# Local attention and its gated MLP: the attention outputs move to VectorE's odd units, a row copy moves by one unit, and the gated residual moves to the next turn

### What is the reference?

```python
def _layer(x, wqkv, qs, ksc, wo, lg, lb, w1, b1, w2, b2):      # run twice (DEPTH = 2)
    b, n, _ = x.shape
    h = shift_token(x)
    q, k, v = jnp.split(h @ wqkv, 3, axis=-1)                  # 8 heads of 64
    ...
    q = l2norm(q) * qs
    k = l2norm(k) * ksc
    q, k = rotary_xpos(q, k)
    o = local_attention(q, k, v)                               # window 64, looks one window back
    o = o.transpose(0, 2, 1, 3).reshape(b, n, INNER)
    x = x + o @ wo
    h = shift_token(x)
    mu = h.mean(-1, keepdims=True)
    var = h.var(-1, keepdims=True)
    h = (h - mu) / jnp.sqrt(var + 1e-05) * lg + lb
    h = h @ w1 + b1
    a, g = jnp.split(h, 2, axis=-1)
    h = a * jax.nn.gelu(g, approximate=False)
    x = x + h @ w2 + b2
    return x
...
x = x + _layernorm(_L2_ffn_ref(_layernorm(x, axis=-1), ...), axis=-1)
```

### What was edited?

Three things move; no operation is added or dropped. In the attention, `front_second` of a lane goes from unit 1 of each half turn to unit 2, and `outputs` of a tile goes from the even unit after the tile (before the end of that unit) to the odd unit after it, where it stands behind `parts`; the outputs left from the last turn go from unit 0 to unit 1. In the MLP of depth 1, the residual of a turn's rows is added one turn later, between the row statistics and the wait for the output, where it used to close the turn; turn 1 is taken out of the loop for that.

```diff
@@ attention, VectorE, turn(i, more, last), in unit u
-                        if u % HALF_U == 1 and more:
+                        if u % HALF_U == 2 and more:
                             front_second(i + 1, 1 - lane)
                         if u % HALF_U == 0:
                             normed(i, 1 - lane, 1)
...
                             normed(ahead, lane, 0)
                         elif lane == 1 or more:
                             parts(ahead, lane, u % HALF_U // 2)
-                        if u % 2 == 0 and u >= 2:
-                            outputs(u // 2 - 1)
+                        if u % 2 == 1 and u >= 3:
+                            outputs((u - 3) // 2)
                         if u % 2 == 1 and u >= 5:
                             add_y((u - 5) // 2, False)
                         if last is not None:
                             outputs_left, add_y_left = finish(i, more, last)
-                            if u == 0:
+                            if u == 1:
                                 outputs_left(3)
@@ gated MLP, VectorE
-                def turn(i, before, more):
+                def turn(i, before, two_before, more):
                     if before is not None:
                         gate(before, GLU - 1)
                     if more:
                         front_stats(i + 1)
+                    if last and two_before is not None:
+                        S.back_residual(eng, chain, two_before, 0, S.r[0])
                     if before is not None:
                         eng.wait_ge(y_in_psum, before + 1)
                     gate(i, 0)
...
                     gate(i, 1)
-                    if before is not None and last:
-                        S.back_residual(eng, chain, before, 0, S.r[0])
                     chain.restart()
...
-                turn(0, None, True)
-                with eng.Fori(1, S.turns - 1) as i:
-                    turn(i, i - 1, True)
-                turn(S.turns - 1, S.turns - 2, False)
+                turn(0, None, None, True)
+                turn(1, 0, None, True)
+                with eng.Fori(2, S.turns - 1) as i:
+                    turn(i, i - 1, i - 2, True)
+                turn(S.turns - 1, S.turns - 2, S.turns - 3, False)
                 gate(S.turns - 1, GLU - 1)
+                if last:
+                    S.back_residual(eng, chain, S.turns - 2, 0, S.r[0])
                 add_out(S.turns - 1)
```

### Where does the old version spend its time?

How to read it: one execution, slowest core, us unless ns; L and a number is a source line. 1 busy time by engine, 2 the same in 40 slices (tenths; PEclk the granted TensorE clock), 3 DMA queues, 4 the chain that set the end, 5 groups by cost and what they waited for, 6 DMA issues and landing times. The chain is left out here.

```text
span 9207.4 us, 154697 instructions
## 1 busy us (share of the span) xinstructions
PE 7964.2 (86%) x54570; PEld 5669.1 (62%) x54586; DVE 6579.6 (71%) x13012; ACT 5609.1 (61%) x9939; POOL 1519.8 (17%) x1289
## 2 busy tenths in 40 slices
PE   6777886999898888888879998588888888879998
PEld 5666665777675444445457776466665666657666
DVE  7999998677566999999933323777755666567776
ACT  6777776777544888877724443255543555427775
POOL 0000000000121010010001111244431343210002
PEclk9888888999999999999989999799999999989999
DMA  1000000000000222222210000000000000000000
GB/s 31 0 0 0 0 0 3 1 0 0 10 0 17 76 75 75 75 83 81 86 60 0 0 0 2 7 0 0 0 4 7 0 0 0 4 8 1 0 0 21
DMA packets 54627, 167.31 MB, mean 18 GB/s; under 512 B 8074, under 2 KB 31200, under 8 KB 37728
## 3 DMA queue, kind: packets, MB, share of 16 engines
q1 hardware_dynamic: 54496, 165.56, 5.0%
HBM read 157.13 MB, written 8.42 MB: 18 GB/s over the span
## 5 line engine op out<-in xcount | busy, mean ns | idle before, releaser
L1973 ACT ACTIVATE l1a_bond<-l1a_bond,l1a_pos 128x512 f32<-128x512 f32 x1024 | 655.8, 718 | 139.2 <-DVE l1a_bond L1704 138.3
L857 ACT ACTIVATE l1f_hT<-l1f_pH,l1f_b 128x512 f32<-128x512 f32 x512 | 351.9, 687 | 503.8 <-PE l1f_pH L776 495.5
L395 DVE TENSOR_TENSOR_SCAN l0a_state<-l0a_decay,l0a_drive 128x1024 f32<-128x1024 f32 x256 | 584.1, 2282 | 34.0 <-ACT l0a_decay L581 34.0
L1704 DVE TENSOR_TENSOR l1a_bond<-l1a_a_bond,l1a_b_bond_in 128x2048 f32<-128x2048 f32 x256 | 584.8, 2284 | 22.6 <-DVE l1a_prod L1665 12.7
L2480 POOL TENSOR_TENSOR l2t_inv<-l2t_n,minus_half 128x16 f32<-128x16 f32 x128 | 420.1, 3282 | 1032.5 <-DVE l2t_n L2385 1032.3
L711 DVE SCALAR_TENSOR_TENSOR l1f_r<-l1f_pY,l1f_gates,l1f_r 128x128 f32<-128x128 f32 x512 | 144.1, 344 | 622.9 <-PE l1f_pY L784 622.9
L1708 DVE TENSOR_TENSOR l1a_dmg<-l1a_a_dmg,l1a_b_dmg 128x2048 f32<-128x2048 f32 x256 | 584.7, 2284 | 0.0
L1792 PEld LDWEIGHTS l1a_p<-l1a_prod,ident 128*128 128x128 f32 x4096 | 473.6, 193 | 161.9 <-DVE l1a_prod L1665 125.5
L494 PE MATMUL l0a_pY<-l0a_prod,ident 128*128 128x256 f32 x2048 | 565.8, 426 | 1.1 <-DVE l0a_prod L400 1.1
L1792 PE MATMUL l1a_p<-l1a_prod,ident 128*128 128x128 f32 x4096 | 491.4, 279 | 70.0 <-DVE l1a_prod L1665 65.6
L575 ACT ACTIVATE l0a_dta<-l0a_dt,l0a_floor,l0a_a_neg 128x255 f32<-128x255 f32 x1024 | 528.4, 590 | 3.6 <-DVEq L352 3.6
(11 more groups left out here) (475 smaller groups left out, 19380.2 us busy)
## 6 DMA issues: line engine op xcount, KB each, us to landing
l1a_window<-val_rows SPq DMA_DIRECT2D x128, 1024.0 KB, 4.6
val_rows<-l1a_val SPq DMA_DIRECT2D x32, 128.0 KB, 1.9
out<-rows SPq DMA_DIRECT2D x1, 4096.0 KB, 15.9
l1f_w<-L_ffn_W SPq DMA_DIRECT2D x1, 2048.0 KB
l2t_wqkv<-L_ffn_wqkv SPq DMA_DIRECT2D x2, 768.0 KB, 4.2
l0a_w_conv<-L_attn_conv_w SPq DMA_DIRECT2D x1, 1024.0 KB, 4.9
l0a_pick<-bc_pick SPq DMA_DIRECT2D x1, 1024.0 KB, 6.9
l0f_w<-L_ffn_w SPq DMA_DIRECT2D x1, 1024.0 KB, 6.6
```

Source lines behind the costliest of these rows:

```text
L395: chain.link(eng.tensor_tensor_scan(out=state[k][:, :, :].rearrange("p g s -> p (g s)"), data0=decay[k][:, :, :].rearrange("p g s -> p (g ...
L1704: eng.tensor_tensor(bond[b % RING][:, :, :, :], windows_of(a_bond, b), b_bond_in[:, half, :, :].unsqueeze(1).to_broadcast([P, BATCH, SEQS, ...
L1973: ins = eng.activation(bond[b % RING][:, j, :, :], bond[b % RING][:, j, :, :], ACT.Gelu, bias=pos[:, k:k + 1])
```

### What were the times without the change?

| | before |
|---|---|
| median of 3 runs | 9210.93 us (9210.85 to 9214.4) |
| profiled execution, its own time | 9209.01 us |
| its span | 9207.4 us, mean granted TensorE clock 0.945 |
| busy: PE, PEld, DVE, ACT, POOL | 86%, 62%, 71%, 61%, 17% |
| stretch 6000 to 6880 us, attention of depth 0 | PE 769.04, DVE 603.38, ACT 482.43, POOL 389.74 us busy of 880, clock 0.99 |
| stretch 7150 to 8000 us, attention of depth 1 | PE 748.88, DVE 558.01, ACT 473.94, POOL 330.94 us busy of 850, clock 0.99 |
| stretch 6910 to 7090 us, MLP of depth 0 | PE 158.04, DVE 93.99 us busy of 180, clock 0.98 |
| stretch 8049 to 8250 us, MLP of depth 1 | PE 158.78, DVE 139.04 us busy of 201, clock 0.97 |

### What was expected?

It expected TensorE to become the limit in the MLP of depth 1, and TensorE and ScalarE to wait for each other in the attention. 21 us saved less 16 lost gave 5 net, about 9206 us, between 9188 and 9220.

### Faster or slower?

Run time stayed within half a per cent, down by 0.36%.

| | before | after |
|---|---|---|
| median, 6 runs each | 9211.60 us (9207.44 to 9214.53) | 9178.85 us (9176.2 to 9183.22) |
| ratio, 95% interval | | 0.9964 (0.9953 to 0.9974): 0.36% faster |
| span of the profiled execution | 9207.4 us | 9174.6 us |
| granted TensorE clock, whole span | 0.945 | 0.947 |

A forecast was written before the change was run, and what follows sets the result against it.

The forecast's parts named there:

- no change that matters: Whole kernel: 5 us net saved, about 9206 us; chance 0.63 for a time within 0.2% of before.
- The MLP's mechanism: Gated MLP of depth 1: residual moved into VectorE's 1.93 us wait, gate comes earlier, TensorE loses its 1.54 us stand.
- Its size: Gated MLP of depth 1: 1.54 us in each of about 14 turns, 21 us saved.
- The attention's loss: Second unit of each half turn: outputs behind squares and products delay weighing by 0.25 us, 64 times, 16 us lost.
- taking VectorE out of its waits for a tile's weighing gives nothing by itself: Attention: TensorE and ScalarE wait for each other, VectorE has slack in most units, so no gain there.

### Why was the prediction wrong: the steady turns were nearly right, the ends of the stages were left out?

The kernel went from 9211.60 to 9178.85 us, 0.36% faster; forecast were 9206 us, between 9188 and 9220, and, most likely, no change that matters. **The main cause of the gain is the gated MLP of depth 1**: with its part of the change alone the kernel took 9178.21 us (ratio 0.9966, 0.9952 to 0.998), with the attention part alone 9208.02 us (ratio 0.9999, 0.999 to 1.0009). In the MLP each turn shrank from 13.03 to 11.29 us, because VectorE no longer does the residual's additions ahead of the gate that TensorE waits for, and its last two turns lost a further 7.6 us.

- **The MLP's mechanism was right.** The forecast said that the residual at the end of a turn holds back the last gate, so that TensorE stands 1.54 us before the output matmuls, and that the residual would fit into VectorE's later wait for those matmuls. In the trace after, that stand is gone, the residual waits for nothing, and a turn takes 11.29 us instead of 13.03. It takes both halves of the mechanism: without the wait for GpSimd, but with the work still at the end of the turn, the turn took 12.36 us. The place of the 2.1 us of work therefore counts more (1.07 us) than the 0.77 us of waiting (0.67 us). One part of it the forecast did not see: at the end of a turn VectorE stood another 0.51 us between the residual and the gate, and with the residual at the head of the next turn, still ahead of the gate and with its wait, that gap was gone and the turn took 12.72 us.
- **Its size was too small, 21 us instead of 30.3.** The term was the idle time, 1.54 us, times 14. The last matmuls ahead of the output matmuls started 2.56 us before them in the old kernel and 0.86 us in the new one, so 1.70 us went there: without a stand the next group starts 0.16 us before the modelled end of the last. The output matmuls themselves took 2.84 instead of 2.94 us. TensorE's stand for the next turn's normalised rows grew by 0.07 us, to 0.57. That makes the 1.74 us, and 22.7 us over 13 turns. The other 7.6 us are the last two turns, to which the forecast gave no term of their own: there TensorE has less to do, VectorE's residual stood in front of the last gate, TensorE stood 4.71 us for it (1.73 after), and its last 24 matmuls ran at half clock, 5.49 us instead of 2.94.
- **The attention's loss was right in place and size.** The forecast said that the outputs, now behind the squares and products, hold back the weighing of the next tile by 0.25 us in each half turn, 16 us in all (its 0.05 us for a semaphore's passage measured 0.08). The steady turn grew from 55.97 to 56.48 us, 0.26 us a half turn, and with the outputs set ahead of the squares and products, all else as changed, it was back at 55.96 us and the kernel at 9159.76 us (ratio 0.9948, 0.9931 to 0.9964).
- **The step that failed: "taking VectorE out of its waits for a tile's weighing gives nothing by itself".** That was argued from steady turns, where TensorE and ScalarE wait for each other, and the ends of the attention stages got no term. In the last half turn of each depth there are no projections to fill the units, and there VectorE's wait reaches TensorE: the maxima of the last unit waited for outputs, which waited for the weighing, and TensorE stood 2.60 us. Then it ran at half clock (granted 0.50, that is 1.2 GHz) for all but the last eight matmuls of the stage, a group of 16 weighing matmuls in 3.71 us instead of 2.04. After the change it stood 1.10 us and kept 2.4 GHz, and the stretch from the last projections to the last output matmul took 37.72 us instead of 45.3, in both depths. With the attention part of the change alone the stretch was 37.72 us too, so it is VectorE's order that did it. These 15.1 us cancel the 14.6 us by which everything ahead of it grew.
- **That it was the clock is shown.** With 12 extra transposes in the attention's gap and 28 in the MLP's, and VectorE's order as before, the clock stayed at 1.00, the attention's ends took 39.53 us each and the last output additions came 10.43 us apart instead of 12.96: 14.0 us less by the timelines, and 9197.23 us measured beside 9212.21 (ratio 0.9985, 0.9975 to 0.9994). So of the return in each attention's end, 7.5 to 7.6 us, the clock is 5.8 and the shorter chain 1.8 us.

So the error of 27 us against the forecast is mostly two omissions of the same kind: 15.1 us at the ends of the attention and 7.6 us at the end of the MLP. The steady MLP turns gave 1.7 us more than forecast, and the attention ahead of its ends lost 1.4 us less (14.6 instead of 16). The rest, 1 to 2 us, lies in stages that the change does not touch, and such stages moved by more than that between traces.

The Trainium skill bears on this in "TensorE: Matmul & The Clock Gate", section "Why this matters for your kernels", which advises against idle gaps between bursts of matmuls, since they drop the clock. The traces agree, with a stand of 4.71 us followed by a granted 0.50, and stands of 1.10, 1.29 and 1.73 us followed by 1.00. The stand of 2.60 us is shorter than the gaps that the section warns of, and 0.50 followed it in both depths all the same; there the measurement decides. The Trainium skill's page "Perfetto Trace Analysis", section "Optimization Strategy", says that a kernel can have several regimes, between which the most contended engine changes. Here the last half turn was such a regime of its own within one stage: from 6855 to 6857 us TensorE was busy 0.00 and VectorE 1.61 of 2.00 us, while over the stage TensorE was the busiest engine (769.04 of 880 us).

What stays open: why one of the first half turns of the attention is also 1.4 us shorter after the change (27.03 instead of 28.47 us), for which no run was made, and what, beside the length of a stand, decides whether and when the clock falls.

### What carries over to other kernels?

A wait of an off-path engine should be judged once for the steady turn and once more for the last turn, where the filling work is missing: there it can reach TensorE, and a stand of a few microseconds can cost its own length and then half the clock for what follows, as the 2.60 us did here. Work that an engine owes to nobody soon belongs into its own longest wait, behind whatever others wait for; to take its wait away but leave it in front of a gate gives less. And when an operation is moved to a later unit, its place within that unit counts: with the outputs ahead of the heavy work the kernel took 9159.76 us, with them behind it 9178.85.

### What did the runs show of the hardware?

- TensorE's granted clock fell to 0.50 after a stand of only 2.60 us, the same in both depths, and stayed there from 6857 to 6869 us although TensorE was busy 11.62 of these 12 us; only the stage's last eight matmuls, at 6870.93 us, took 1.16 us as at full clock. Twelve transposes, 1.47 us of work, in that gap kept it at 1.00; what was left of the gap was 1.29 us.
- In the run that dropped only the wait for GpSimd, TensorE stood 3.92 us ahead of the last 24 output matmuls, and they took 4.58 us, between the 5.49 us at half clock and the 2.94 us at full clock. In the run with the residual at the head of the next turn the stand was longer, 4.62 us, and the same matmuls took less, 4.37 us (granted 0.66 on average, 0.50 in their first 2.7 us). So the length of the stand alone does not say how much the matmuls behind it lose.
- The weight load that in the changed kernel had to wait for VectorE's outputs stands 0.23 us, and the trace books that to "issue"; with the outputs set ahead of the squares the same load carries no wait. The column of releasers alone would have hidden the attention's loss; the length of the turn shows it.
- In the kernel before, a gap of 0.51 us on VectorE at the end of each MLP turn is booked to a ScalarE activation that the operation behind it does not need: with the wait for GpSimd left out the gap was 0.61 us, booked to VectorE's own last addition, and the gate started before that activation.
